# A two-graph residual and graph-attention kernel: the order of its middle and its tail, and where graph 0's outputs and the x part of the gate are made

## The chip, the cores and the metric

The kernel runs on all 8 cores of one Trainium2 chip; each core works on its own two graphs and nothing passes between cores. The metric is the device time in microseconds of the slowest core. A core has four engines that compute, each with its own queue worked off in order: TensorE (PE, matmuls and transposes), VectorE (DVE), ScalarE (ACT) and GpSimd (POOL). SyncE (SP) issues most of the DMAs. Engines wait for one another through semaphores.

## The reference

Sixteen graphs of 512 nodes with 128 features; per core two of them, called graph 0 and graph 1.

```python
def L0(x, mask, ...):                       # per graph
    h = relu(bn1(conv1(x^T)));  h = bn2(conv2(h))          # conv2 has 17 taps over the nodes
    x_conv = relu(h + x^T)^T
    s = x @ w_se.T + b_se                                   # 3 columns
    A = exp(-(|s_n|^2 + |s_m|^2 - 2 s_n.s_m)) * mask
    x_nmp = A @ relu(x @ w_msg.T + b_msg)
    gi = concat(x_conv, x_nmp) @ w_ih.T + b_ih;  gh = x @ w_hh.T + b_hh
    r = sigmoid(gi_r + gh_r);  z = sigmoid(gi_z + gh_z)
    n = tanh(gi_n + r * gh_n)
    return (1 - z) * n + z * x
x = layernorm(x + L0(x, adj))
def L1(x, adj, ...):
    z = x @ W.T + bW;  e = leaky(ai_n + aj_m)               # two columns of z give ai, aj
    att = softmax(concat(where(adj > 0, e, -9e15), sink))   # over m
    return att[:, :, :n] @ z
x = layernorm(x + L1(x, adj))
```

## The kernel before

Every tile has 128 partitions. In the first layer features lie on the partitions and the 512 nodes in a row; in the second, nodes lie on the partitions in four chunks of 128 (`c` 0 to 3). The gates of graph 0 are worked as one part (k = 0), those of graph 1 as two halves of the nodes (k = 1, 2). A helper's arguments are (graph), (graph, chunk) or (part).

Each engine's program is a list of calls written by hand, and its queue has that order; nothing reorders it. A call's helper first waits for the semaphores it needs, so an instruction that waits holds up all that stands behind it on its engine.

First layer. `conv1` and `h_out` make h1. The second convolution is split into even and odd nodes: `conv2_shared` (nine taps with summed weights), `conv2_even` (nine) and `conv2_odd` (eight), each tap three matmuls of 256 columns on high and low parts. `message` gives the messages and three columns, from which GpSimd's `distance_columns` makes the tile uv; `uv_turn` transposes it, ScalarE's `U_out` and `V_out` copy it, `distances(g, c)` are matmuls on them into two banks in turn, `exp_dist` on ScalarE evacuates them to E, `mask_AT` multiplies with the adjacency, `aggregate` sums. A bank of `distances` is free when the exponential two chunks before has read it. `hidden_gate`, `rz_sums` (x and aggregate part), `conv_rz`, `n_sum` and `conv_n` are the gates' matmuls. Then come tr and tz (`r_gate`, `z_gate` on ScalarE, tanh of half the argument), q1 and q2 (`n_hidden`, `n_sum` on VectorE), nn (`n_gate`, ScalarE), 3 + tz (`z_gate_3`, ScalarE), x_part (`x_times`, GpSimd), n_part (`n_times`) and y (`y_sum`, VectorE).

Second layer. `y_turn` and `z_product` read y on TensorE; `norm_stats`, `norm_moments`, `norm_var` (VectorE) and `norm_scale` (GpSimd, a power) give the norm's scale; `x1_out(k)` on ScalarE writes the normed x out of the banks of y^T, `z_scaled` or `z_rows` write z. `z_columns` gives ai and aj, `aj_everywhere` spreads aj over a bank, `edges` (VectorE, L985) adds the mask and takes a row minimum, `row_least` and `row_negative` make the row's shift, `leaky` and `exp_scores` (ScalarE) make the weights. `p_turn(g, c)` transposes a chunk of them on TensorE, `p_out` copies it to pT, `attention(g, c)` multiplies with z. `second_sum(g, c)` (VectorE) divides, adds x1 and writes y2; `out_stats`, `out_moments`, `out_var`, `out_scale` (GpSimd), `out_shift` and `output` are the last norm; SyncE stores.

Buffers that both graphs use in turn tie the order of the tail. y2, mv2 and rstd2 hold one graph at a time: `second_sum(1, c)` waits for `output(0, c)` and `out_scale(1, c)` for all four. The transposed weights of graph 1's chunks 1 and 2 go to the two banks that held its y^T (B_R and B_Z), and `p_turn` waits for the x1 of every part of its graph (L1287 to L1288, `for k in parts_of[g]: pe.wait_ge(s[f"x1_done{k}"], 1)`); of graph 1 these are `x1_out(1)` and `x1_out(2)`. `attention(1, c)` waits for all four `second_sum(0, c)`.

## Time and profile before

| | |
|---|---|
| median of 2 runs | 85.1 us (84.97 to 85.23) |
| the profiled execution | 85.79 us |
| its span, slowest core (core 0) | 84.0 us (all cores 82.4 to 84.0) |
| TensorE matmul, busy | 72.3 us (86%) |
| VectorE | 51.7 us (62%) |
| ScalarE | 47.4 us (56%) |
| GpSimd | 33.0 us (39%) |
| granted clock of TensorE, mean of a core | 0.985 to 1.000 |

The span is the time from the first to the last instruction of the core; the execution's own time has the launch and the end around it. Busy shares are means over the span. A group in the timeline begins at its first instruction's start, and "idle before" says how long the engine had nothing and what ended that. Back-to-back instructions overlap by about 0.1 us, since one starts before the last has drained.

### The profile page before, as it was taken

To read this page: it belongs to the slowest core of one execution; us is meant where nothing else is said; L and a number is where in the kernel's file an instruction comes from. 1 tells how busy PE (TensorE), PEld (TensorE's weight loads), DVE (VectorE), ACT (ScalarE), POOL (GpSimd) and SP (SyncE) were. 2 spreads that over 40 slices of the span, in tenths; PEclk is the share of its full clock that TensorE was granted. 3 is DMA by queue.
4 is the path that set the end of the run, shared out by engine and by line. 5 is a ranking of instruction groups with operands and counts; after the bars stand their busy time and mean duration, and the time that the engine had idled before them with its cause. 6 is when DMAs were issued, how large, how long until landed. Compare 5 with 4: busy or idle time off the path is not lost. (4 is left out here: it accounts for less than half of the span.)

```text
span 84.0 us, 1440 instructions; the slowest of 8 cores (82.4 to 84.0 us)
## 1 busy us (share of the span) xinstructions
PE 72.3 (86%) x404; PEld 54.0 (64%) x405; DVE 51.7 (62%) x171; ACT 47.4 (56%) x94; POOL 33.0 (39%) x64
## 2 busy tenths in 40 slices
PE   4849999989999996899999999999969889589700
PEld 1127767867874761434999946999848778387600
DVE  1000995599899390045787785081399796929980
ACT  2324695056470842578603478951995899799400
POOL 5043999996047098009304100000330623040370
PEclk9999999999999999999999999999999999999998
DMA  1999999999993000000000000000000000000024
GB/s 9 223 200 265 214 256 387 258 303 279 317 356 137 26 4 0 4 0 0 4 8 0 0 0 0 0 0 0 0 0 0 8 0 4 0 0 0 30 95 125
DMA packets 4647, 7.37 MB, mean 88 GB/s; under 512 B 416, under 2 KB 1952, under 8 KB 4640
## 3 DMA queue, kind: packets, MB, share of 16 engines
q1 hardware_dynamic: 4352, 7.15, 29.7%
q10 hardware_dynamic: 288, 0.14, 0.6%
q8 instruction: 3, 0.05, 0.2%
q14 instruction: 4, 0.03, 0.1%
HBM read 6.76 MB, written 0.52 MB: 87 GB/s over the span
## 5 line engine op out<-in xcount | busy, mean ns | idle before, releaser
L1145 PE MATMUL bank<-hh,wh 128*128 128x256 f32 x43 | 13.2, 307 | 0.0
L1146 PE MATMUL bank<-hl,wh 128*128 128x256 f32 x43 | 12.1, 281 | 0.0
L1147 PE MATMUL bank<-hh,wl 128*128 128x256 f32 x43 | 12.1, 281 | 0.0
L1308 PE MATMUL bank<-z,attention_space 128*128 128x128 f32 x64 | 8.2, 280 | 1.2 <-ACT attention_space L579 1.1
L1145 PEld LDWEIGHTS bank<-hh,wh 128*128 128x128 f32 x43 | 8.1, 188 | 1.5 <-issue 1.5
L1308 PEld LDWEIGHTS bank<-z,attention_space 128*128 128x128 f32 x64 | 7.6, 191 | 1.9 <-ACT attention_space L579 1.3
L363 POOL TENSOR_TENSOR x_part<-tz,xT 128x256 f32<-128x256 f32 (+1 forms) x3 | 2.8, 922 | 14.8 <-ACT tz L539 14.8
L1146 PEld LDWEIGHTS bank<-hl,wh 128*128 128x128 f32 x43 | 8.1, 189 | 0.2 <-issue 0.2
L1147 PEld LDWEIGHTS bank<-hh,wl 128*128 128x128 f32 x43 | 8.1, 189 | 0.0
L1247 PE MATMUL bank<-AT,msg 128*128 128x512 f32 x16 | 7.2, 592 | 0.0
L613 ACT ACTIVATE attention_space<-attention_space,z_att 128x512 f32<-128x512 f32 x8 | 5.7, 719 | 1.4 <-DVE amin L985 1.3
L787 DVE SCALAR_TENSOR_TENSOR q<-tr,ghb 128x256 f32<-128x256 f32 (+1 forms) x3 | 1.5, 512 | 7.3 <-ACT tr L523 7.3
L410 POOL TENSOR_TENSOR rstd<-var_eps,half_power 128x1 f32<-128x1 f32 (+1 forms) x5 | 3.3, 675 | 6.9 <-DVE var_eps L945 6.9
L492 ACT ACTIVATE E<-bank 128x512 f32<-128x512 f32 x8 | 4.4, 593 | 2.5 <-PE bank L1184 2.5
L561 ACT ACTIVATE attention_space<-attention_space,neg_max 128x512 f32<-128x512 f32 x8 | 5.7, 714 | 0.2 <-issue 0.2
L1001 DVE TENSOR_TENSOR attention_space<-attention_space 128x512 f32<-128x512 f32 x2 | 1.4, 688 | 7.1 <-DMA attention_space<-weights_dram 7.1
L1317 PE MATMUL bank<-blank 128*128 128x512 bf16 x12 | 4.4, 504 | 1.5 <-DVE blank L710 1.2
L373 POOL TENSOR_TENSOR rstd<-var_eps,half_power 128x2 f32<-128x2 f32 (+1 forms) x3 | 2.8, 930 | 6.8 <-DVE var_eps L832 6.7
L985 DVE CUSTOM_DVE_ANT_0 attention_space<-adj_in,bank 128x512 f32<-128x512 f32 x8 | 5.3, 680 | 0.2
L1295 PE MATMUL bank<-ident,attention_space 128*128 128x128 f32 x32 | 4.6, 277 | 0.2
L889 DVE TENSOR_TENSOR AT<-E,adjT 128x512 f32<-128x512 f32 x7 | 4.7, 688 | 0.0
L1247 PEld LDWEIGHTS bank<-AT,msg 128*128 128x128 f32 x16 | 2.9, 190 | 2.9 <-issue 2.9
(142 smaller groups left out, 178.9 us busy)
## 6 DMA issues: line engine op xcount, KB each, us to landing
...
```

The costliest lines, as they stand in the source:

```text
L492: act.activation(E[:, c % 2, :], (B_A, B_B)[c % 2][:], ACT.Exp).then_inc(s["E_done"], 1)
L561: act.activation(scores[:, c, :], scores[:, c, :], ACT.Exp, bias=neg_max[:, c:c + 1], accum_out=row_sum[:, c:c + 1]).then_inc(s["p_done"], 1)
L613: act.activation(scores[:, c, :], ajm[:, c, :], ACT.Prelu, bias=z_att[:, c, AI:AI + 1], scale=-1.0, alpha=ALPHA).then_inc(s["e_done"], 1)
L889: dve.tensor_tensor(AT[:, c, :], E[:, c % 2, :], adjT[:, g, c, :], ALU.mult).then_inc(s[f"AT_done{c}"], 1)
L985: dve.tensor_tensor_reduce(out=ajm[:, c, :], in0=no_edge[:, g, c, :], in1=AJ_BANK[g][:], scale=1.0, scalar=3.0e38, op0=ALU.add, op1=ALU.mi ...
L1145: pe.matmul(out, w[0], r[0], start=start, stop=False)
L1146: pe.matmul(out, w[0], r[1], start=False, stop=False)
L1147: return pe.matmul(out, w[1], r[0], start=False, stop=stop)
L1247: last = pe.matmul(B_A[:], msg[:, c, :], AT[:, c, :], start=c == 0, stop=c == C - 1)
L1295: last = pe.transpose(chunk(P_BANK[g][c], m), scores[:, c, m * P:(m + 1) * P], ident[:])
L1308: last = pe.matmul(chunk(OUT_BANK[g][c], c), pT[:, c, m * P:(m + 1) * P], z[:, g, m, :], start=m == 0, stop=m == C - 1)
L1317: pe.matmul(bank[:], blank[:, 0:P], blank[:], start=True, stop=True)
```

## The change

Graph 0's four outputs are written by GpSimd (a subtraction and a product with two scalars per row) and no longer by ScalarE; `out_shift` and its tile are gone, and GpSimd's queue has the four outputs ahead of graph 1's `out_scale`. `z_gate_3`, `x_times` on GpSimd and their tile are gone; x_part = (tz + 3) · x is one VectorE instruction. pT of graph 1's chunks 0 and 1 is copied by VectorE. `rz_sums` is split into `rz_hidden` (x part) and `rz_messages` (aggregate part), with `conv_rz` between them for graph 0; the bank of `p_turn(1, 2)` changes from B_Z, which holds the y^T of part 2, to B_D; the keep-warm matmuls are gone. Every engine's list has a new order. The helper `p_turn` waits for both `x1_done` of graph 1 ahead of every chunk, as before. Not in the diff below: VectorE's earlier calls up to n_sum(0), where the shared sum, centre_W, messages(1, 1) and the convolution sum come earlier and x_low(1) later; and TensorE's convolution of graph 0, where uv_turn(0) comes ahead of it, message(1, 1) ahead of the aggregate, and the distances after 4, 8 and 11 taps; ScalarE's h_out(1) comes ahead of exp_dist(0, 2).

```diff
--- before.py
+++ after.py
...
-        P_BANK = [(B_C, B_D, B_C, B_D)] * (G - 1) + [(B_C, B_R, B_Z, B_A)]
+        P_BANK = [(B_C, B_D, B_C, B_D)] * (G - 1) + [(B_C, B_R, B_D, B_A)]
...
+            def output(g, c):
+                pool.wait_ge(s["rstd2_done"], C * g + c + 1)
+                pool.tensor_scalar(out_sb[:, g, c, :], y2[:, c, :], mv2[:, c, 0:1], rstd2[:, c:c + 1],
+                                   ALU.subtract, ALU.mult).then_inc(s[f"out_done{g}"], 1)
 
 
             setup()
@@ -420,18 +416,19 @@
             fold_gate_biases()
             h_difference(1)
             weights_low("hh")
+            distance_columns(1)
             edge_mask(1, 1)
-            distance_columns(1)
             mask_AT(1, 1)
-            x_times(0)
             norm_scale(0)
-            x_times(1)
-            x_times(2)
             norm_scale(1)
             norm_scale(2)
             z_biased(1)
             z_biased(2)
             out_scale(0, 0, 4)
+            output(0, 0)
+            output(0, 1)
+            output(0, 2)
+            output(0, 3)
             out_scale(1, 0, 1)
...
+            message_relu(1)
             W_out()
             hidden_n(0)
-            message_relu(1)
             U_out(1)
             V_out(1)
             r_gate(0)
+            z_gate(0)
             exp_dist(1, 0)
+            n_gate(0)
             exp_dist(1, 1)
-            z_gate(0)
-            z_gate_3(0)
-            n_gate(0)
             exp_dist(1, 2)
             exp_dist(1, 3)
             hidden_n(1)
@@ -666,42 +652,34 @@
             exp_scores(0, 0)
             exp_scores(0, 1)
             exp_scores(0, 2)
+            leaky(0, 3)
             conv_relu(1)
-            leaky(0, 3)
+            exp_scores(0, 3)
             sink_exp(0)
             z_gate(1)
             r_gate(1)
-            z_gate_3(1)
+            n_gate(1)
+            z_gate(2)
             r_gate(2)
-            z_gate(2)
-            n_gate(1)
-            z_gate_3(2)
+            p_out(0, 0)
             n_gate(2)
-            exp_scores(0, 3)
             p_out(0, 1)
-            p_out(0, 0)
             p_out(0, 2)
             p_out(0, 3)
             z_scaled(1)
             x1_out(1)
-            x1_out(2)
+            z_scaled(2)
             leaky(1, 0)
             leaky(1, 1)
-            z_scaled(2)
             exp_scores(1, 0)
             exp_scores(1, 1)
             leaky(1, 2)
-            p_out(1, 0)
             leaky(1, 3)
-            p_out(1, 1)
             exp_scores(1, 2)
             sink_exp(1)
             exp_scores(1, 3)
-            output(0, 0)
-            output(0, 1)
+            x1_out(2)
             p_out(1, 3)
-            output(0, 2)
-            output(0, 3)
 
...
+            def x_times(k):
+
+                g, at = PARTS[k][0], nodes(k)
+                dve.wait_ge(s["tz_done"], k + 1)
+                if g:
+                    dve.wait_ge(s["y_done"], parts_to[g - 1])
+                dve.scalar_tensor_tensor(out=x_part[:, at], in0=tz[:, at], scalar=3.0, in1=xT[:, g, at], op0=ALU.add,
+                                         op1=ALU.mult).then_inc(s["x_part_done"], 1)
 
...
+            n_sum(0)
             mask_AT(1, 0)
-            n_sum(0)
+            x_times(0)
             n_times(0)
             y_sum(0)
             mask_AT(1, 2)
@@ -1055,24 +1037,24 @@
             row_negative(0, 1)
             row_least(0, 2)
             row_negative(0, 2)
-            conv_sum_up(1)
             edges(0, 3)
             row_least(0, 3)
             row_negative(0, 3)
-            denominator(0, 0, 2)
-            inverse(0, 0, 2)
+            conv_sum_up(1)
+            denominator(0, 0, 4)
+            inverse(0, 0, 4)
             n_hidden(1)
             n_sum(1)
+            x_times(1)
+            n_times(1)
             n_hidden(2)
+            y_sum(1)
             n_sum(2)
-            n_times(1)
-            y_sum(1)
+            x_times(2)
+            norm_stats(1)
             n_times(2)
             y_sum(2)
-            norm_stats(1)
-            denominator(0, 2, 4)
             norm_moments(1)
-            inverse(0, 2, 4)
             norm_var(1)
             norm_stats(2)
             norm_moments(2)
@@ -1085,35 +1067,32 @@
             out_stats(0, 0)
             edges(1, 0)
             edges(1, 1)
-            out_moments(0, 0)
             row_least(1, 0)
             row_least(1, 1)
-            second_sum(0, 1)
             row_negative(1, 0)
-            second_sum(0, 2)
             row_negative(1, 1)
-            out_stats(0, 1)
-            out_stats(0, 2)
-            out_moments(0, 1)
-            second_sum(0, 3)
-            out_moments(0, 2)
             edges(1, 2)
             edges(1, 3)
             row_least(1, 2)
+            row_least(1, 3)
+            row_negative(1, 2)
+            row_negative(1, 3)
+            second_sum(0, 1)
+            second_sum(0, 2)
+            p_out(1, 0)
+            out_stats(0, 1)
+            out_stats(0, 2)
+            p_out(1, 1)
+            second_sum(0, 3)
             out_stats(0, 3)
-            row_negative(1, 2)
+            out_moments(0, 0)
+            out_moments(0, 1)
+            out_moments(0, 2)
+            p_out(1, 2)
             out_moments(0, 3)
-            row_least(1, 3)
             out_var(0, 0, 4)
-            row_negative(1, 3)
-            denominator(1, 0, 1)
-            denominator(1, 1, 2)
-            denominator(1, 2, 3)
-            inverse(1, 0, 1)
-            inverse(1, 1, 2)
-            out_shift(0, 0, 4)
-            inverse(1, 2, 3)
-            p_out(1, 2)
+            denominator(1, 0, 3)
+            inverse(1, 0, 3)
             denominator(1, 3, 4)
             second_sum(1, 0)
             inverse(1, 3, 4)
...
-            def rz_sums(k, gates):
-
+            def rz_hidden(k, gates):
 
                 g, at = PARTS[k][0], nodes(k)
                 pe.wait_ge(split["hh"], 1)
-                pe.wait_ge(gates_loaded, 16)
-                pe.wait_ge(s["xn_done"], g + 1)
+                pe.wait_ge(s[f"xl_done{g}"], 1)
                 for a in gates:
                     if RZ[k][a].tensor.name == B_R.name:
                         pe.wait_ge(s["conv_sum_done"], g + 1)
                     else:
                         pe.wait_ge(s["x_shared_done"], g + 1)
                     three(RZ[k][a], weight(HH + a), [p[:, at] for p in x_parts(g)], a == 0 or g < G - 1, False)
-                    pe.matmul(RZ[k][a], gate_w[:, IH_MSG + a, :], xn[:, at], start=False, stop=False)
+
+            def rz_messages(k, gates):
+
+                g, at = PARTS[k][0], nodes(k)
+                pe.wait_ge(gates_loaded, 16)
+                pe.wait_ge(s["xn_done"], g + 1)
+                for a in gates:
+                    last = pe.matmul(RZ[k][a], gate_w[:, IH_MSG + a, :], xn[:, at], start=False, stop=g < G - 1)
+                if g < G - 1:
+                    last.then_inc(s["rz_mm"], 1)
 
             def conv_rz(k):
 
                 g, at = PARTS[k][0], nodes(k)
+                pe.wait_ge(gates_loaded, 16)
                 pe.wait_ge(s["xc_done"], g + 1)
                 for a in (0, 1):
-                    last = pe.matmul(RZ[k][a], gate_w[:, IH_CONV + a, :], xc[:, at], start=False, stop=a > 0 or g < G - 1)
-                last.then_inc(s["rz_mm"], 1)
+                    last = pe.matmul(RZ[k][a], gate_w[:, IH_CONV + a, :], xc[:, at], start=False, stop=g == G - 1 and a > 0)
+                if g == G - 1:
+                    last.then_inc(s["rz_mm"], 1)
 
...
                 if c >= 2 and g < G - 1:
                     pe.wait_ge(s[f"pT_done{c - 2}"], g + 1)
+                elif c == 2:
+                    pe.wait_ge(s["ajm_done"], C * (g + 1))
                 if g and c == 0:
                     pe.wait_ge(s["pT_done2"], g)
                 for m in range(C):
...
             turn_W()
             hidden_gate(0)
-            rz_sums(0, (0,))
-            rz_sums(0, (1,))
+            rz_hidden(0, (0, 1))
+            conv_rz(0)
+            rz_messages(0, (0, 1))
             uv_turn(1)
-            conv_rz(0)
+            n_sum(0)
+            conv_n(0)
             distances(1, 0)
             distances(1, 1)
-            n_sum(0)
-            conv_n(0)
+            conv2_shared(1, 0, 1)
             distances(1, 2)
             distances(1, 3)
-            conv2_shared(1, 0, 3)
-            conv2_shared(1, 3, 6)
+            conv2_shared(1, 1, 6)
             conv2_shared(1, 6, EVEN)
             y_turn(0)
...
-            rz_sums(2, (0, 1))
-            rz_sums(1, (0, 1))
+            rz_hidden(2, (0, 1))
+            rz_messages(2, (0, 1))
+            rz_hidden(1, (0, 1))
+            rz_messages(1, (0, 1))
             conv_rz(1)
-            conv_rz(2)
             n_sum(1)
             conv_n(1)
+            conv_rz(2)
             n_sum(2)
             conv_n(2)
             p_turn(0, 0)
-            p_turn(0, 1)
             y_turn(1)
             z_product(1)
+            p_turn(0, 1)
             y_turn(2)
             z_product(2)
             p_turn(0, 2)
             p_turn(0, 3)
             attention(0, 0)
             aj_everywhere(1)
-            keep_warm(0)
             attention(0, 1)
             attention(0, 2)
             attention(0, 3)
             p_turn(1, 0)
             p_turn(1, 1)
             attention(1, 0)
+            p_turn(1, 2)
             attention(1, 1)
-            p_turn(1, 2)
             p_turn(1, 3)
             attention(1, 2)
             attention(1, 3)
```

TensorE, middle, from the first gate's aggregate part on: before, with uv the distance columns of graph 1, xn the aggregate, xc the convolution, V,U the distances.

```order
L1231 MATMUL bank<-xn,gate_w 128x512
L1145 MATMUL bank<-xh,wh 128x512
L1146 MATMUL bank<-xl,wh 128x512
L1147 MATMUL bank<-xh,wl 128x512
L1231 MATMUL bank<-xn,gate_w 128x512
L1172 MATMUL bank<-ident,uv 48x128 x4
L1238 MATMUL bank<-xc,gate_w 128x512 x2
L1184 MATMUL bank<-V,U 128x512 x2
L1388 MATMUL bank<-xn,gate_w 128x512
L1394 MATMUL bank<-xc,gate_w 128x512
L1184 MATMUL bank<-V,U 128x512 x2
L1145 MATMUL bank<-hh,wh 128x256
```

The change, from within the second gate's x part on:

```order
L1125 MATMUL bank<-xl,wh 128x512
L1126 MATMUL bank<-xh,wl 128x512
L1225 MATMUL bank<-xc,gate_w 128x512 x2
L1215 MATMUL bank<-xn,gate_w 128x512 x2
L1151 MATMUL bank<-ident,uv 48x128 x4
L1374 MATMUL bank<-xn,gate_w 128x512
L1380 MATMUL bank<-xc,gate_w 128x512
L1163 MATMUL bank<-V,U 128x512 x2
L1124 MATMUL bank<-hh,wh 128x256
L1125 MATMUL bank<-hl,wh 128x256
L1126 MATMUL bank<-hh,wl 128x256
L1163 MATMUL bank<-V,U 128x512 x2
```

The convolution part (xc) now stands ahead of the aggregate part (xn), the turn of uv behind both; the gate n's two products come right behind the turn, and between the two pairs of distances stands the first of the nine shared taps.

ScalarE, middle, graph 0's gates (tr, tz, nn) and graph 1's distance exponentials (E), before:

```order
L568 ACTIVATE U<-bank 16x512
L485 ACTIVATE V<-bank 16x512
L523 ACTIVATE tr<-bank,gru_half 128x512
L492 ACTIVATE E<-bank 128x512 x2
L531 ACTIVATE tz<-bank,gru_half 128x512
L539 ACTIVATE tz<-tz,three_col 128x512
L546 ACTIVATE nn<-q,cols 128x512
L492 ACTIVATE E<-bank 128x512 x2
```

and in the change:

```order
L559 ACTIVATE U<-bank 16x512
L482 ACTIVATE V<-bank 16x512
L520 ACTIVATE tr<-bank,gru_half 128x512
L529 ACTIVATE tz<-bank,gru_half 128x512
L489 ACTIVATE E<-bank 128x512
L537 ACTIVATE nn<-q,cols 128x512
L489 ACTIVATE E<-bank 128x512 x3
```

One exponential of graph 1, not two, stands ahead of nn, and 3 + tz is gone.

ScalarE, tail, from graph 1's x1 on (x is x1; of attention_space, with z_att leaky, with neg_max exp_scores, from a bank the copy to pT), before:

```order
L622 ACTIVATE x<-bank,shift,rstd 128x128 x4
L613 ACTIVATE attention_space<-attention_space,z_att 128x512 x2
L593 ACTIVATE z<-bank,rstd 128x128 x2
L561 ACTIVATE attention_space,row_sum<-attention_space,neg_max 128x512 x2
L613 ACTIVATE attention_space<-attention_space,z_att 128x512
L579 ACTIVATE attention_space<-bank 128x512
L613 ACTIVATE attention_space<-attention_space,z_att 128x512
L579 ACTIVATE attention_space<-bank 128x512
L561 ACTIVATE attention_space,row_sum<-attention_space,neg_max 128x512
L553 ACTIVATE sink<-neg_max,sink_col 128x4
L561 ACTIVATE attention_space,row_sum<-attention_space,neg_max 128x512
L583 ACTIVATE out_sb<-y,shift,rstd 128x128 x2
```

and in the change, from z_scaled(1) on:

```order
L580 ACTIVATE z<-bank,rstd 128x128 x2
L609 ACTIVATE x<-bank,shift,rstd 128x128 x2
L580 ACTIVATE z<-bank,rstd 128x128 x2
L600 ACTIVATE attention_space<-attention_space,z_att 128x512 x2
L552 ACTIVATE attention_space,row_sum<-attention_space,neg_max 128x512 x2
L600 ACTIVATE attention_space<-attention_space,z_att 128x512 x2
L552 ACTIVATE attention_space,row_sum<-attention_space,neg_max 128x512
L544 ACTIVATE sink<-neg_max,sink_col 128x4
L552 ACTIVATE attention_space,row_sum<-attention_space,neg_max 128x512
L609 ACTIVATE x<-bank,shift,rstd 128x128 x2
L570 ACTIVATE attention_space<-bank 128x512
```

The second half of x1, x1_out(2), went from ahead of graph 1's leaky to behind its last exponential; two copies and the outputs are gone from here.

VectorE, tail, from row_negative(1, 2) and (1, 3) on in the change (y<-bank,rden,x is second_sum, COPY the copy to pT, mv<-stats out_moments):

```order
L950 SCALAR_TENSOR_TENSOR neg_max<-u_min 128x1 x2
L848 SCALAR_TENSOR_TENSOR y<-bank,rden,x 128x128 x2
L895 COPY attention_space<-bank 128x512
L853 BN_STATS stats<-y 128x6 x2
L895 COPY attention_space<-bank 128x512
L848 SCALAR_TENSOR_TENSOR y<-bank,rden,x 128x128
L853 BN_STATS stats<-y 128x6
L857 BN_AGGR mv<-stats 128x2 x3
L895 COPY attention_space<-bank 128x512
L857 BN_AGGR mv<-stats 128x2
L931 TENSOR_SCALAR var_eps<-mv 128x4
L918 TENSOR_TENSOR den<-row_sum,sink 128x3
```

Here second_sum(0, 3) stands behind the copies of pT(1, 0) and pT(1, 1), and the last moments of graph 0 behind that of pT(1, 2). Before, the copies of the first two were not on this engine and second_sum(0, 1) stood behind two of the four mask passes.

## Rows read from the trace of the kernel before

**Rows 1.** Busy time by stretch: length, each engine, granted clock, DMA share, GB/s.
```profile
39.40:54.60 15.20, 15.20 (x106) 13.16 (x106) 9.67 (x36) 8.69 (x18) 2.63 (x2) 1.00 0.01 2
...
68.00:78.00 10.00, 8.61 (x64) 7.22 (x64) 7.61 (x41) 9.11 (x22) 1.74 (x2) 1.00 0.00 1
```

**Rows 2.** The chain that ended last, one piece: start us, us, what.
```profile
76.50 0.70 DVE attention_space L909
```

**Rows 3.** Timeline, TensorE, middle: start, us, group, [idle before <- releaser].
```profile
18.36 0.73 PE L1184 MATMUL bank<-V,U 16*128 16x512 f32 x2 [0.23 <-ACT U L568]
...
28.63 0.48 PE L1145 MATMUL bank<-xh,wh 128*128 128x512 f32 x1
...
33.89 0.60 PE L1172 MATMUL bank<-ident,uv 128*48 128x128 f32 x4 [1.06 <-issue]
...
34.32 1.88 PE L1238 MATMUL bank<-xc,gate_w 128*128 128x512 f32 x4
...
39.36 0.39 PE L1145 MATMUL bank<-hh,wh 128*128 128x256 f32 x1
...
42.67 0.60 PE L1257 MATMUL bank<-ident,y 128*128 128x128 f32 x4
```

**Rows 4.** Timeline, ScalarE, middle.
```profile
34.52 0.59 ACT L568 ACTIVATE U<-bank 16x512 fp32r<-16x512 f32 x1 [2.55 <-PE bank L1172]
...
36.24 0.69 ACT L523 ACTIVATE tr<-bank,gru_half 128x512 f32<-128x512 f32 x1 [0.52 <-PE bank L1238]
...
39.60 0.72 ACT L546 ACTIVATE nn<-q,cols 128x512 f32<-128x512 f32 x1 [0.37 <-DVE q L796]
```

**Rows 5.** Timeline, VectorE, from 16 to 64 us.
```profile
16.64 2.85 DVE L893 TENSOR_TENSOR xl<-xT,xh 128x512 fp32r<-128x512 f32 x1
...
36.96 0.69 DVE L787 SCALAR_TENSOR_TENSOR q<-tr,ghb 128x512 f32<-128x512 f32 x1 [5.26 <-ACT tr L523]
...
60.63 0.42 DVE L796 TENSOR_TENSOR q<-q,bank 128x256 f32<-128x256 f32 x1 [0.48 <-PE bank L1394]
...
63.48 0.43 DVE L813 TENSOR_TENSOR y<-x_part,nn 128x256 f32<-128x256 f32 x1
```

**Rows 6.** Timeline, ScalarE, tail.
```profile
66.80 1.53 ACT L622 ACTIVATE x<-bank,shift,rstd 128x128 f32<-128x128 f32 x4
...
68.42 1.34 ACT L613 ACTIVATE attention_space<-attention_space,z_att 128x512 f32<-128x512 f32 x2
...
75.60 0.72 ACT L561 ACTIVATE attention_space<-attention_space,neg_max 128x512 f32<-128x512 f32 x1
...
76.48 0.88 ACT L583 ACTIVATE out_sb<-y,shift,rstd 128x128 f32<-128x128 f32 x2
```

**Rows 7.** Timeline, TensorE, tail.
```profile
68.37 2.84 PE L1308 MATMUL bank<-z,attention_space 128*128 128x128 f32 x24
...
71.32 1.38 PE L1295 MATMUL bank<-ident,attention_space 128*128 128x128 f32 x8
```

**Rows 8.** Timeline, GpSimd.
```profile
29.22 2.16 POOL L383 TENSOR_SCALAR adj_in<-adj_in 128x512 f32<-128x512 f32 x1 [2.43 <-DMA adj_in<-adj_dram]
...
32.25 0.28 POOL L343 TENSOR_SCALAR uv<-uv 128x24 f32<-128x24 f32 x1
...
67.01 0.72 POOL L402 TENSOR_TENSOR z<-z,rows 128x256 f32<-128x256 f32 x1 [0.49 <-ACT z L593]
...
74.04 1.02 POOL L410 TENSOR_TENSOR rstd<-var_eps,half_power 128x4 f32<-128x4 f32 x1 [2.97 <-DVE var_eps L945]
```

**Rows 9.** Timeline, VectorE, tail.
```profile
73.73 0.17 DVE L945 TENSOR_SCALAR var_eps<-mv 128x4 f32<-128x4 f32 x1
...
77.50 0.35 DVE L862 SCALAR_TENSOR_TENSOR y<-bank,rden,x 128x128 f32<-128x128 f32 x1
...
77.77 0.48 DVE L867 BATCH_NORM_STATS2 stats<-y 128x6 f32<-128x128 f32 x2
```

**Rows 10.** Busy time after TensorE's last matmul, columns as in rows 1.
```profile
79.30:84.00 4.70, 0.00 (x0) 0.00 (x0) 2.22 (x10) 0.00 (x0) 1.98 (x4) 0.94 0.36 112
```

69 lines of the change are left out of this document (20 added, 49 removed).

## The prediction

> **What bounds the kernel now.** I read the busy time by stretch first [rows 1]. TensorE is busy for all of 39.4 to 54.6 us; ScalarE is far from full there. From 68 to 78 us ScalarE is busy 9.1 of 10 us. So the middle is priced by TensorE's queue and its waits, and the tail by the order in which ScalarE, VectorE and TensorE hand work to each other. The chain of waits [rows 2] confirms the tail: graph 1's last transposes wait for ScalarE's exponentials, and VectorE's evacuation of one at 76.50 releases the last attention matmuls, behind which stand only sums and norms. The timelines [rows 3 to 9] give the durations. The profiled execution took 85.79 us around a span of 84.0; the median of the runs is 85.1. I work out a difference on the profile's clock and add it to 85.1.
>
> **Middle, graph 0.** The u/v turn of graph 0 moves ahead of the convolution, so the 0.23 us wait before the distances at 18.36 goes [rows 3]. Of graph 1's message products one pair moves ahead of the aggregate: no more work. TensorE then reaches hidden_gate(0) at 28.63 − 0.23 = 28.40. Before, hidden_gate and both gates' x and aggregate parts ran until the wait of 1.06 that ends at 33.89, and took 4.1 (33.89 − 1.06 − 28.63, less 0.1, since a matmul's end lies that far behind the next one's start). The wait was for uv_turn(1), because its columns on GpSimd stood behind an edge mask of 2.16 us that waited for its DMA [rows 3, 8]. Now the columns come before that mask, and the convolution part (1.88, less the same 0.1: 1.8) stands before uv_turn(1). The turn comes at 28.40 + 4.1 + 1.8 = 34.3, with no wait. TensorE has won 0.23 + 1.06, about 1.3 us of waiting.
>
> It loses that again. ScalarE evacuates U and V ahead of r_gate(0), so U starts 0.63 after the turn as before, at 34.94 (34.52 after 33.89 [rows 3, 4]), V 0.6 later, tr 0.5 after that at 36.04, and with 0.6 for each step (0.59 to 0.72 long, overlapping by 0.1) tz at 36.64 and exp_dist(1,0) from 37.25 to 37.85. Before, both first exponentials ran ahead of the z gate; now exp_dist(1,1) stands behind n_gate(0), which needs VectorE's q2. From tr to q1 it is 0.72 (36.24 to 36.96 [rows 4, 5]); I take the same from q1 to q2 and on to the n gate, both of 0.7 us and a handover: the n gate at 38.20, exp_dist(1,1) 0.63 later, done at 39.4. distances(1,3) needs that bank, and behind it in TensorE's queue are eight of the nine shared taps. They start at 39.87 and take 8 × 0.3675 = 2.94 (nine took 39.36 to 42.67 [rows 3]), so y_turn(0) comes at 42.8 against 42.67: **+0.15**. Waits of 1.3 us are exchanged for one of about 1.0 and for two more breaks in the stream. y(0) itself is ready about 1.2 us earlier, since 3 + tz is no longer made by two engines, but nobody waits for it: TensorE gets to y_turn(0) later. From there to the end of the convolution TensorE has no wait before and gets none, as its inputs from graph 0 come no later than before.
>
> **Middle, graph 1.** z_gate(1) waits for the same matmuls. q2 of the first half waited 0.48 for TensorE before [rows 5] and now doesn't, as n_sum(1) and conv_n(1) stand before conv_rz(2): 60.24 against 60.63, of 0.42; n_gate(1) 60.7 to 61.2. But the second half is late: z_gate(2) and r_gate(2) now stand behind n_gate(1), two steps of 0.4 to 0.5, so tr(2) is done at 61.96, and VectorE has y_sum(1) behind n_hidden(2). q1(2), y(1), q2(2), then n_gate(2) and the two last sums, each of 0.42 to 0.5 with its handover, end with y(2) at 64.66 against 63.91 (63.48 + 0.43 [rows 5]), 0.75 late. Of this 0.3 was waiting on VectorE before (statistics of the first half and two small denominators, now gone from there): leaky(1,0) comes at 68.87 against 68.42 [rows 6], **+0.45**. With the middle's 0.15 it starts at 69.0. The added x_times of VectorE, 0.42 for a half, lie inside this; GpSimd's go.
>
> **Tail: the term that decides.** ScalarE loses graph 0's four outputs and two evacuations of pT (2 × 0.88 [rows 6] and 2 × 0.6), and x1_out(2) goes from ahead of leaky(1,0) to behind exp_scores(1,3). But p_turn(1,0), the first transpose of graph 1's weights, waits for x1_done2: the wait stands in the helper for every chunk, unchanged, although the new bank of chunk 2 leaves x1_out(2)'s bank alone. So all four p_turns now wait for nearly the last thing that ScalarE does:
> - leaky(1,0) 69.0; four leaky at 0.63 (two take 1.34, overlap taken off), four exponentials at 0.71 with their read-outs, the sink 0.19, half of the x1 group of 1.53, 0.77: 6.32, so x1_done2 comes at 75.35 [rows 6].
> - p_turn(1,0) 75.40 (71.32 before [rows 7]). VectorE, which now evacuates it, stands waiting there and gets it 0.62 later (four transposes take 0.60, as at 33.89 [rows 3]): 76.02.
> - In VectorE's queue between this and second_sum(0,3): p_out(1,0) 0.61 (0.70 less the overlap [rows 2]), two statistics 0.39, p_out(1,1) 0.61, then second_sum(0,3) itself 0.35: 77.98 [rows 9].
> - attention(1,0) waits for second_sum(0,3) (y2_done at 4): 78.03. It takes 0.95 (24 passes, three chunks' worth, take 2.84 [rows 7]), p_turn(1,2) stands behind it: 78.98; VectorE p_out(1,2) 79.60 to 80.21.
> - Behind p_out(1,2) stand out_moments(0,3) and out_var(0): 80.45. GpSimd's power follows 0.31 after and takes 1.02 (73.73, 74.04 [rows 8, 9]): 81.78.
> - GpSimd then writes output(0,0) and output(0,1), and second_sum(1,0) and (1,1) wait for them, as they overwrite y2. No row has GpSimd on this form. Between 0.28 (L343, 128x24) and 2.16 (L383, 128x512); a quarter of the latter is 0.54, half of the 0.72 for 128x256 is 0.36 [rows 8]. I take **0.45**: output(0,1) is done at 82.73.
> - second_sum(1,1) 82.78 against 77.50 [rows 9], **+5.3**. From there on order and work are as before.
>
> The keep-warm matmuls that go lay beside a wait and cost nothing in themselves. The other edits (shared_sum, edge masks, centre_W, h_out(1) earlier) sit on VectorE and ScalarE under a full TensorE. If an edge mask or x_low (2.85 [rows 5], where 0.7 is usual for 512 columns) comes out dearer, the 5.26 us for which VectorE waits before 36.96 cover it; without that cover it would cost the 2.85 once more, less the 0.7, 2.2.
>
> Sum: 0.15 + 0.45 enter through leaky(1,0), the rest is the new chain, in all +5.3: 85.1 + 5.3 = **90.4 us**. (On the profiled execution, 91.1.)
>
> **Rivals.**
> - *The relief of ScalarE pays* (the other side). exp_scores(1,3) starts at 69.0 + 4 × 0.63 + 3 × 0.71 + 0.19 = 73.84 instead of 75.60. If x1_out(2) did not hold the transposes, all behind it would come 1.8 earlier: 83.3 us. It decides at the point where x1_out(2) ends: before about 73.8 this holds, and I have it at 75.35. Against it speaks that the wait is written in the code; for it only that the profile shows ScalarE full. 4 in 100.
> - *TensorE's clock falls in the tail.* Before, it waited up to about a microsecond at a time in 68 to 78 us, with the granted clock at 1.00 (2.4 GHz) [rows 1], and the clock fell only after the last matmul, to a mean of 0.94 from there to the end [rows 10]. Now it waits from about 70.0 to 72.7 (attention(0,3) needs second_sum(0,1), which went behind all four mask passes of graph 1 and their eight small ones), from 73.7 to 75.4 and until 78.0, with 0.95 and 0.9 us of work between. At 1.2 GHz the matmul links of the chain (0.62 + 0.95 + 0.62) cost between nothing and 2.2 more; I take 1.1: 91.5. 16 in 100. Here the Trainium skill, page "TensorE: Matmul & The Clock Gate", "Part 4: PE-mode transpose", has a rule: transposes do not count as work in the way that matmuls do. By it the two p_turns would not help to hold the clock, which would put the time at 91.5 rather than 90.4; the transposes of before at full clock [rows 7] stand among matmuls and don't tell.
> - *The middle keeps its 1.3 us.* If exp_dist(1,1) is not what distances(1,3) waits for, the gain goes through to the tail: 89.1. 10 in 100.
> - *Only TensorE's chain counts.* If GpSimd's outputs lie beside other work after all, the end is set by attention(1,3): p_turn(1,2) 78.98, attention(1,1), p_turn(1,3) 80.4, p_out(1,2) 80.2, then two attentions of 0.95 until 82.7, against 79.3, from where TensorE has nothing more [rows 10]: +3.4, 88.5. 6 in 100.
>
> **The numbers.** The chain as worked out has 62 in 100 and its own range is 89.5 to 91.3 (0.3 for each of the middle and the gates, 0.3 less to 0.6 more for the outputs). With the clock case above and the kept microsecond below, the range is **88.8 to 92.3**. 2 in 100 remain for something that makes up for all of it. A change of 2% (1.7 us) is about what can be told from none. Faster 0.04, same 0.02, slower 0.94.
>
> **What would show it.** In the profile after: p_turn(1,0) (128x128 transposes, L1285) released by ScalarE's x1 at about 75.4, with TensorE idle ahead of it; VectorE's first pT copy waiting for TensorE for some 3 us from 73.0; second_sum(1,0) waiting for GpSimd's out_sb at about 82.3; a wait of about 1 us before distances(1,3) at 38.4 and none before uv_turn(1); exp_scores(1,3) near 73.8. A first transpose of graph 1 near 71 to 72 us would prove me wrong, and outputs on GpSimd of well over 0.5 us each would make it slower than the range.

## The result, and the profile after

| | before | after |
|---|---|---|
| median | 85.38 us (84.97 to 86.03, 10 runs) | **96.56 us** (95.74 to 97.22, 11 runs) |
| ratio | | 1.1287, 95% interval 1.1238 to 1.1336 |
| profiled execution, span of the slowest core | 85.79, 84.0 (core 0) | 97.1, 95.3 (core 6) |
| mean granted clock of a core | 0.985 to 1.000 | 0.903 to 0.929 |

The change costs 11.2 us. The forecast was +5.3, 90.4 us with a range from 88.8 to 92.3: the direction was right, the size was missed by 5.9, and the time lies outside the range. Medians are over all executions; ratios, here and below, are over those in which the cores of neither die ran slow.

The page of after, busy tenths in 40 slices of 2.38 us, and the granted clock in tenths of full speed:

```profile
PE   5699999999999998599999999996797138699400
PEclk9999999999999999855799999999999965556997
```

The second row is the surprise: half clock (1.2 instead of 2.4 GHz) in the middle, from about 40 to 46 us, and again in the tail. Windows of the slowest core (6) follow, with the columns of [rows 1], whose two windows had 1.00 for the clock, the last number but two.

```profile
39.40:54.60 15.20, 14.84 (x78) 12.77 (x79) 10.13 (x35) 4.98 (x11) 3.01 (x2) 0.78 0.01 2
...
76.00:80.00 4.00, 2.38 (x15) 2.22 (x16) 0.26 (x1) 2.41 (x8) 0.00 (x0) 0.64 0.00 0
80.00:84.00 4.00, 2.73 (x13) 2.36 (x12) 2.18 (x9) 0.00 (x0) 0.00 (x0) 0.50 0.00 0
84.00:88.00 4.00, 4.00 (x24) 4.00 (x23) 1.40 (x6) 0.60 (x1) 1.93 (x3) 0.58 0.00 0
```

**Middle.** TensorE's timeline answers to [rows 3] (L1151 is the u/v turn, L1163 the distances, L1124 to L1126 a shared tap, L1245 y_turn(0)):

```profile
34.38 0.60 PE L1151 MATMUL bank<-ident,uv 128*48 128x128 f32 x4
...
37.65 0.35 PE L1124 MATMUL bank<-hh,wh 128*128 128x256 f32 x1 [0.29 <-ACT tz L529]
...
39.76 0.76 PE L1163 MATMUL bank<-V,U 16*128 16x512 f32 x1 [1.09 <-ACT E L489]
...
42.53 0.41 PE L1124 MATMUL bank<-hh,wh 128*128 128x256 f32 x1
42.75 0.41 PE L1125 MATMUL bank<-hl,wh 128*128 128x256 f32 x1
42.96 0.41 PE L1126 MATMUL bank<-hh,wl 128*128 128x256 f32 x1
...
45.73 0.93 PE L1245 MATMUL bank<-ident,y 128*128 128x128 f32 x4
```

The order's part is as forecast: no wait before the u/v turn, which comes at 34.38 (forecast 34.3), and one of 1.09 before distances(1,3). But the taps behind it follow each other at 0.21 us a matmul where before they took 0.12, so y_turn(0) comes at 45.73 and not at 42.8. The clock had fallen by the end of the wait: the product at 39.76 takes 0.76 where core 5's takes 0.47. Core 5 of the same execution has the same wait of 1.09 and kept its clock, 1.00 from 39.4 to 46. This is its y_turn(0), and its span is the shortest of the eight (92.1 us):

```profile
42.84 0.60 PE L1245 MATMUL bank<-ident,y 128*128 128x128 f32 x4
```

So the forecast of 42.8 for y_turn(0) holds on the one core whose clock held, though with some luck: this core runs 0.28 ahead of core 6, and that covers an exponential that came later than forecast. From distances(1,3) to y_turn(0) it is 3.36 us on core 5, 4.84 to 4.87 on cores 0, 1, 2 and 4 (0.74 to 0.77 from 39.4 to 46), and 5.97 or 5.98 on cores 3, 6 and 7 (0.50 to 0.52).

**Tail**, core 6. ScalarE, then TensorE (L1285 p_turn, L1298 attention), then VectorE (L895 p_out, L848 second_sum), then GpSimd; they answer to [rows 6 to 9].

```profile
76.92 0.71 ACT L552 ACTIVATE attention_space<-attention_space,neg_max 128x512 f32<-128x512 f32 x1
...
77.62 0.79 ACT L609 ACTIVATE x<-bank,shift,rstd 128x128 f32<-128x128 f32 x2
```

```profile
75.86 1.13 PE L1298 MATMUL bank<-z,attention_space 128*128 128x128 f32 x8 [2.69 <-DVE y L848]
78.61 1.94 PE L1285 MATMUL bank<-ident,attention_space 128*128 128x128 f32 x8 [1.62 <-ACT attention_space L552]
81.82 2.05 PE L1298 MATMUL bank<-z,attention_space 128*128 128x128 f32 x8 [1.27 <-DVE y L848]
83.66 1.06 PE L1285 MATMUL bank<-ident,attention_space 128*128 128x128 f32 x4
```

```profile
79.74 0.69 DVE L895 COPY attention_space<-bank 128x512 f32<-128x512 f32 x1 [3.76 <-PE bank L1285]
...
88.02 0.35 DVE L848 SCALAR_TENSOR_TENSOR y<-bank,rden,x 128x128 f32<-128x128 f32 x1 [1.64 <-POOL out_sb L406]
...
88.81 0.35 DVE L848 SCALAR_TENSOR_TENSOR y<-bank,rden,x 128x128 f32<-128x128 f32 x1 [0.37 <-POOL out_sb L406]
```

```profile
85.96 1.02 POOL L401 TENSOR_TENSOR rstd<-var_eps,half_power 128x4 f32<-128x4 f32 x1 [13.03 <-DVE var_eps L931]
87.09 3.14 POOL L406 TENSOR_SCALAR out_sb<-y,mv,rstd 128x128 f32<-128x128 f32 x4
```

Every link that the prediction named is here in its order. p_turn(1,0) starts 0.2 behind the end of x1_out(2) (77.62 + 0.79); the row names the exponentials of L552 as what came last, but the last of those, with its read-out, ended at 77.72. On core 5 it starts at 75.37, against 75.40 forecast. From it to second_sum(1,1) it is 10.20 us on both cores, against 7.38 forecast. The eight transposes take 1.94 us, eight attention products 2.05 (at full clock 1.13, in the first row), and an output of GpSimd 0.785 (four in 3.14).

### The profile page after: what moved, and what is told of

Same layout as the page of the kernel before. It is cut to its first block, busy times and chain, and to the rows that moved or that the text cites. A ratio compares the mean times of both kernels' runs of the same rounds, so it can differ in the third digit from the quotient of the medians.

```text
span 95.3 us, 1417 instructions; the slowest of 8 cores (92.1 to 95.3 us)
## 1 busy us (share of the span) xinstructions
PE 78.1 (82%) x402; PEld 60.3 (63%) x402; DVE 52.6 (55%) x168; ACT 43.3 (45%) x85; POOL 34.1 (36%) x65
## 4 chain that ended last, share of the span: by engine, by line
PE 56%; DVE 12%; issue 10%; DMA 7%; POOL 5%; ACT 4%; SPq 1%; POOLq 1%; DVEq 0%; ACTq 0%
PE bank L1124 9%; PE bank L1125 8%; PE bank L1126 7%; PE bank L1235 7%; DMA attention_space<-weights_dram 7%; PE bank L1215 4%; POOL out_sb L406 3%; PE bank L1298 3%; PE bank L1285 3%; PE bank L1225 3%; PE bank L1163 2%; PE bank L1346 2%; POOL rstd L401 2%; PE bank L1257 2%; PE bank L1245 2%
## 5 line engine op out<-in xcount | busy, mean ns | idle before, releaser
L1124 PE MATMUL bank<-hh,wh 128*128 128x256 f32 x43 | 14.4, 334 | 0.3 <-ACT tz L529 0.3
L1298 PE MATMUL bank<-z,attention_space 128*128 128x128 f32 x64 | 10.2, 318 | 4.0 <-DVE y L848 4.0
L1125 PE MATMUL bank<-hl,wh 128*128 128x256 f32 x43 | 13.2, 306 | 0.0
L1126 PE MATMUL bank<-hh,wl 128*128 128x256 f32 x43 | 13.1, 306 | 0.0
L1298 PEld LDWEIGHTS bank<-z,attention_space 128*128 128x128 f32 x64 | 9.5, 231 | 4.5 <-issue 4.5
L1124 PEld LDWEIGHTS bank<-hh,wh 128*128 128x128 f32 x43 | 9.2, 215 | 2.2 <-issue 2.2
L1125 PEld LDWEIGHTS bank<-hl,wh 128*128 128x128 f32 x43 | 9.3, 215 | 0.2 <-issue 0.2
L1126 PEld LDWEIGHTS bank<-hh,wl 128*128 128x128 f32 x43 | 9.2, 215 | 0.0
L570 ACT ACTIVATE attention_space<-bank 128x512 f32<-128x512 f32 x5 | 2.9, 596 | 10.7 <-PE bank L1285 10.7
L1285 PE MATMUL bank<-ident,attention_space 128*128 128x128 f32 x32 | 6.3, 348 | 1.6 <-ACT attention_space L552 1.6
L1285 PEld LDWEIGHTS bank<-ident,attention_space 128*128 128x128 f32 x32 | 5.2, 184 | 1.9 <-ACT attention_space L552 1.8
L552 ACT ACTIVATE attention_space<-attention_space,neg_max 128x512 f32<-128x512 f32 x8 | 5.7, 709 | 0.0
L895 DVE COPY attention_space<-bank 128x512 f32<-128x512 f32 x3 | 2.1, 686 | 6.3 <-PE bank L1285 6.3
```

The lines of the kernel that those rows point to most:

```text
L552: act.activation(scores[:, c, :], scores[:, c, :], ACT.Exp, bias=neg_max[:, c:c + 1], accum_out=row_sum[:, c:c + 1]).then_inc(s["p_done"], 1)
L1124: pe.matmul(out, w[0], r[0], start=start, stop=False)
L1125: pe.matmul(out, w[0], r[1], start=False, stop=False)
L1126: return pe.matmul(out, w[1], r[0], start=False, stop=stop)
L1285: last = pe.transpose(chunk(P_BANK[g][c], m), scores[:, c, m * P:(m + 1) * P], ident[:])
L1298: last = pe.matmul(chunk(OUT_BANK[g][c], c), pT[:, c, m * P:(m + 1) * P], z[:, g, m, :], start=m == 0, stop=m == C - 1)
```

## The experiments

All times are medians; the kernel before ran beside each, at 85.4 to 86.1 us, and the ratios are to it. It stood (runs named by their first two characters) at 85.4 to 85.5 beside after, m1, m2, t1, t2, d1, b6 and b7, and at 86.0 to 86.1 beside c1, t3, t4 and b1 to b5. Between kernels of different groups a difference of medians can therefore be off by some 0.6 us, and the ratios are the safer comparison. My theory: the order costs the forecast 5.3, and the rest is half clock in both places, with dearer outputs on GpSimd. The rivals: the waits alone cost the 11 us and the clock lies beside them; or the narrow products bring the clock down wherever they stand; or one holder (x1's wait, graph 0's sums, GpSimd) explains the tail. "Blank matmuls" are the kernel's own keep-warm matmuls on zeros, which add no result; `fill(bank, n, wait)` issues n of them in TensorE's queue, behind the wait that it is given.

**What the clock costs.** Middle filled:

```diff
             distances(1, 2)
+            fill(B_C, 5, ("msg_raw_done", 2 * G))
             distances(1, 3)
```

> The changed kernel with five matmuls on a blank tile (128x512, bf16, 0.22 us each) into an unused bank between distances(1, 2) and distances(1, 3), so that TensorE has work in the wait, which stays as long. Theory A (idleness lets the clock fall): the clock stays at 2.4 GHz, the taps take 0.12 again, total 93.4 us, with the wait for ScalarE's exponential still there. Theory B (the wait itself and its length is what costs): no change, 96.6 us.

**94.44 us** (ratio 1.103, 1.097 to 1.108): 2.1 less by blank work alone, since the wait remains (on its slowest core distances(1,3) starts at 39.85, 5.40 behind the u/v turn; in after it is 5.38). All eight cores show 1.00 from 39.4 to 46, and y_turn(0) is 2.5 earlier than in after. The time is 1.0 above the 93.4 that I expected: the taps give back 2.5 and not 3.1, and after's profiled execution, from which I had the 3.1, lies 0.5 above its median.

```profile
43.25 0.60 PE L1245 MATMUL bank<-ident,y 128*128 128x128 f32 x4
```

Tail filled: 12, 7 and 5 blank matmuls ahead of attention(0,3), p_turn(1,0) and attention(1,0).

> The changed kernel with matmuls on a blank tile in three waits of the tail: 12 before attention(0, 3), 7 before p_turn(1, 0), 5 before attention(1, 0). Theory A (the clock fell in the tail because TensorE was idle from 73 to 79 us but for one attention): the clock stays, p_turn(1, 0) to its consumer takes 0.6 instead of 1.1, attention(1, 0) 0.95 instead of 1.85, p_turn(1, 2) 0.6 instead of 1.1, in all 1.9 less: 94.6 us. Theory B (the tail's chain is bound by the other engines' queues): no change, 96.6 us.

**94.91** (1.111, 1.103 to 1.119), 1.65 less. The granted clock is 1.00 from 72 to 84 on all eight cores. On the slowest (5), p_turn(1,0) to second_sum(1,1) shrinks from 10.20 to 8.40:

```profile
78.78 1.06 PE L1285 MATMUL bank<-ident,attention_space 128*128 128x128 f32 x8 [0.21 <-issue]
...
81.52 1.13 PE L1298 MATMUL bank<-z,attention_space 128*128 128x128 f32 x8 [0.60 <-DVE y L848]
```

```profile
87.18 0.35 DVE L848 SCALAR_TENSOR_TENSOR y<-bank,rden,x 128x128 f32<-128x128 f32 x1 [0.37 <-POOL out_sb L406]
```

Both at once:

> After's kernel with the blank matmuls of m2_fill_middle and of t2_fill_tail together, every order and wait as in after. Theory A (the clock's part is the sum of the two, and the order's part is what my prediction had worked out): 96.56 less 2.1 less 1.65 = 92.8 us, the granted clock 1.00 from 34 to 88 us on all cores. Rival B (filling one place helps the other anyway, since the records of both lie on the same path): 94 us or more.

**93.31** (1.093, 1.088 to 1.099): 3.25 of the 11.2 are the clock's (3.0 by the ratios), a little less than the sum of the two; I had expected 92.8. The slowest core has 1.00 in every window from 0 to 84 us. Its p_turn(1,0) comes at 76.06 and its second_sum(1,1) at 84.45, against 75.40 and 82.78 forecast: at full clock the forecast is short by 0.66 up to the turn and by 1.0 behind it, the outputs' part of it 0.67 (two, each 0.335 dearer). Its span is 7.0 above before's, its median 7.9. Of this difference 0.56 is the choice of the profiled execution (before's lies 0.41 above its median, this one's 0.15 below), and the rest is time outside the spans (2.16 here, 1.79 before).

**What makes the clock fall in the middle.** The wait removed by ScalarE's order:

```diff
             exp_dist(1, 0)
-            n_gate(0)
             exp_dist(1, 1)
+            n_gate(0)
```

> The changed kernel (96.56 us) with one call moved on ScalarE: exp_dist(1, 1) goes ahead of n_gate(0) again. Theory A (the wait of 1.09 us before distances(1, 3) lets TensorE's clock fall, and the eight shared taps at 1.2 GHz cost about 3.1 us more): the wait goes and the clock stays, y_turn(0) at about 41.7 instead of 45.9, total 92.3 us. Theory B (the clock falls there for another reason, such as the narrow distance products or all cores together): only the wait goes, 95.4 us, and the taps stay at 0.21 us each matmul.

**94.26** (1.100, 1.094 to 1.107), between the two forecasts. The wait of 1.09 is gone and only the 0.29 is left, yet four of the eight cores (0, 1, 4, 7) fall to half clock:

```profile
39.40:46.00 6.60, 6.60 (x46) 6.47 (x45) 5.08 (x15) 1.28 (x2) 0.81 (x1) 0.81 0.01 2
```

That is core 0. My theory A had the wait of 1.09 as the cause. It can't be the whole of it: without it the clock still falls on half of the cores. The next kernel adds to this edit a change of TensorE's order, three more taps ahead of distances(1,2) and (1,3):

```diff
-            conv2_shared(1, 0, 1)
+            conv2_shared(1, 0, 4)
             distances(1, 2)
             distances(1, 3)
-            conv2_shared(1, 1, 6)
+            conv2_shared(1, 4, 6)
```

> After's kernel with the middle's two waits both covered: exp_dist(1,1) stands ahead of n_gate(0) on ScalarE, and on TensorE three more of graph 1's shared taps are put ahead of distances(1,2) and (1,3), so that the wait for the exponentials has wide products in front of it. Theory A (the clock falls in the middle where waits and narrow products stand together): no wait over 0.4 us between 34 and 43, clock full on every core, y_turn(0) at about 41.9 us where after has 45.9, time about 92.5 us. Rival B (the narrow products alone bring the clock down wherever they stand): four or more cores show half clock between 39 and 47, time about 94 us, as in m1_exp_first. Tail unchanged for both.

**93.46** (1.088, 1.082 to 1.095), 1.0 above what I expected, though the kernel before stood 0.6 higher beside it too. All cores have 1.00 from 34 to 54.6, and y_turn(0) is 0.36 earlier than it was before (42.67). On its slowest core (4):

```profile
39.40:46.00 6.60, 6.50 (x48) 5.69 (x47) 6.06 (x15) 1.78 (x4) 1.90 (x2) 1.00 0.02 4
```

```profile
42.31 0.66 PE L1245 MATMUL bank<-ident,y 128*128 128x128 f32 x4
```

m1_exp_first and c1_spread keep TensorE equally busy from 34 to 39.4, 5.10 or 5.11 of 5.40 us on every core, with the same wait of 0.29 and the same narrow products. They differ in what stands between the two pairs of 16-row products: one tap (three wide matmuls) or four. So neither the narrow products by themselves nor the idle time alone decides here. In the profiled executions four cores of m1_exp_first lose their clock with the 16-row products close together, seven with the wait of 1.09 added (after), and with blank matmuls in that wait (m2_fill_middle) none. No run moved the 48-row turn, so its part stays open, and so does why one core falls and another doesn't. The middle's whole price is 96.56 − 93.46 = 3.1 us (3.5 by the ratios), and about 8 are left for graph 1's gates and the tail.

**What holds the tail.** p_turn waits for the first half of x1 alone:

```diff
-                for k in parts_of[g]:
-                    pe.wait_ge(s[f"x1_done{k}"], 1)
+                pe.wait_ge(s[f"x1_done{parts_of[g][0]}"], 1)
```

> The changed kernel with p_turn of graph 1 waiting for x1_out(1) alone; the bank of x1_out(2) is not written by it any more. Theory A (x1_out(2) holds the transposes, and behind it second_sum(0, 1) is next, which attention(0, 3) waits for until 75.9): p_turn(1, 0) at 77.0 instead of 78.6, 94.9 us if the clock falls again, 93.1 if it stays. Rival (attention(0, 3) and the links behind p_out(1, 0) set the tail, x1_out(2) lies beside them): under 0.5 us, 96.1 or more. The prediction's rival, that all of ScalarE's relief comes through once this wait is gone, would give over 3 us less.

**94.56** (1.103, 1.095 to 1.110), near theory A with half clock. On the slowest core (7) the turn of graph 1 comes 1.03 behind the start of attention(0,3), which itself waits for second_sum(0,1), put behind all the mask passes:

```profile
74.54 1.23 PE L1297 MATMUL bank<-z,attention_space 128*128 128x128 f32 x8 [2.69 <-DVE y L848]
75.57 1.91 PE L1284 MATMUL bank<-ident,attention_space 128*128 128x128 f32 x8
```

So a second hold stands close behind the first. To lift it too, graph 0's sums and statistics go among graph 1's mask passes, as before's kernel has them, with the three p_outs behind:

```diff
             row_least(1, 1)
+            second_sum(0, 1)
             row_negative(1, 0)
+            second_sum(0, 2)
...
             row_negative(1, 3)
-            second_sum(0, 1)
-            second_sum(0, 2)
             p_out(1, 0)
```

> After's kernel with graph 1's p_turn waiting for the first half of x1 alone (as t1_no_x1_wait) and VectorE's second sums and statistics of graph 0 placed among graph 1's mask passes, as before's kernel has them, so that the copies of P^T and graph 0's outputs no longer stand behind one another. Theory A (with the x1 wait gone, what holds graph 1's copies and sums is the row of graph 0's sums behind the mask passes): p_turn(1,0) at about 74 us, p_out(1,0) at once behind it, graph 0's outputs on GpSimd done by 81 us, second_sum(1,1) at about 78 plus 3.4 from the middle = 81 to 82, time 87 to 89 us. Rival B (GpSimd's outputs or attention space stay the bound): second_sum(1,0) at 84.9 as in t1_no_x1_wait, time 94 to 95 us.

**89.35** (1.038, 1.031 to 1.045): 5.2 below the kernel with the x1 edit alone (5.5 by the ratios). On its slowest core the turn is at 74.11 and second_sum(1,1) at 80.93. On c1_spread's middle the two edits come together (b1_middle_and_tail), and then the early sums alone (b4_x1_wait_back):

> c1_spread's middle and t3_sums_early's tail together. If the 11.2 us are two separate amounts (middle 3 to 4, tail 7 to 8), this gives back both: 83 to 85.5 us, at or below the kernel before (85.4). If they are not additive (the middle's delay was partly hidden in the tail's waits), 86 us or more.

> b1_middle_and_tail with the wait for the second half of x1 given back to p_turn(1,0). The price of x1_out(2)'s late place by itself, with the sums of graph 0 out of the way: x1(2) ends at about 76.1 us, p_turn(1,0) starts then instead of at 71.1, and attention(1,0) after turn and copy at about 78 instead of 74.67. Theory A (the two placements are each enough to delay the tail): +2.5 to +3.5 us over b1, 89.6 to 90.6 us. Rival B (the wait costs little once the sums are early, as it gave only 2.0 in t1_no_x1_wait): under +1.5, 88.6 or less.

With both, **87.10** (1.014, 1.008 to 1.020); with the x1 wait given back, **91.15** (1.064, 1.056 to 1.071). So in a sound middle the sums alone give 93.46 − 91.15 = 2.3, and the x1 wait behind them 4.05 (4.2 by the ratios), more than the 2.5 to 3.5 that I expected; in after's order it gave 2.0. TensorE waits almost 5 us for it:

```profile
75.74 1.94 PE L1285 MATMUL bank<-ident,attention_space 128*128 128x128 f32 x8 [4.97 <-ACT attention_space L552]
```

b1_middle_and_tail missed its 83 to 85.5. On its slowest core (3) the turn stands ready at about 72, but VectorE makes the first copy behind the masks, at 73.92. Before, ScalarE made it. TensorE waits 2.25, and from 72 to 80 us six cores have 0.79 in the mean and spans of 84.5 to 85.8; the two that keep 1.00 have 83.3 and 83.7:

```profile
74.67 1.54 PE L1297 MATMUL bank<-z,attention_space 128*128 128x128 f32 x8 [2.25 <-DVE attention_space L895]
```

**The outputs on GpSimd.** y2, its moments and 1/sigma doubled, so that graph 1's sums don't wait for them:

```diff
-        y2 = sb("y2", [P, C, D])
+        y2 = sb("y2", [P, G, C, D])
...
-                if g:
-                    dve.wait_ge(s[f"out_done{g - 1}"], c + 1)
```

> After's kernel with a second set of y2, its moments and 1/sigma, one for each graph, so that graph 1's second sums do not wait for graph 0's outputs on GpSimd. Theory A (the four outputs of 0.785 us are the last link of the tail): second_sum(1,0) at about 86.3 us instead of 88.0 and the time 1.5 to 2 us down, 94.6 to 95.1 us. Rival B (the chain of turns, copies and attention ends there anyway): less than 0.5 us down, 96.1 us or more.

**96.33** (1.116, 1.106 to 1.126): 0.2 less by the medians, 1.1 by the ratios, whose intervals overlap, so the time alone doesn't part the two theories; theory A's 1.5 to 2 is reached by neither. The traces do part them. From p_turn(1,0) to the end of the last output it is 14.38 us in after (78.61 to 92.99) and 14.09 here (78.71 to 92.80). second_sum(1,1) comes 1.95 earlier, at 86.86, but graph 1's powers stand on GpSimd behind the four outputs, and VectorE waits for them:

```profile
87.18 3.14 POOL L404 TENSOR_SCALAR out_sb<-y,mv,rstd 128x128 f32<-128x128 f32 x4
90.29 2.12 POOL L399 TENSOR_TENSOR rstd<-var_eps,half_power 128x1 f32<-128x1 f32 x4
```

```profile
90.89 0.35 DVE L895 TENSOR_SCALAR out_sb<-y,mv,rstd 128x128 f32<-128x128 f32 x1 [0.44 <-POOL rstd L399]
```

So the outputs hold the end in two ways: in after by y2, where two of them count, and here through GpSimd's queue, where all four (3.14) stand ahead of the powers.

**Can this order win?** From b1_middle_and_tail on: p_out(1,0) ahead of edges(1,3); or 6 blank matmuls ahead of attention(1,0); or both (with 4).

> b1_middle_and_tail with one edit: p_out(1,0) ahead of edges(1,3) on VectorE instead of behind the mask passes. Theory A: attention(1,0) starts at about 73.2 instead of 74.67, exp(1,3) 0.6 us later than in b1; time 0.5 to 1.5 us under b1's 87.1, 85.6 to 86.6. Rival B (exp(1,3) sets the end): 87.1 us or more.

> b1_middle_and_tail with 6 blank matmuls in TensorE's wait ahead of attention(1,0). Granted clock 1.00 between 72 and 80 on every core instead of 0.66 to 0.91. If the clock is what keeps b1 above its expected 83 to 85.5 us: 0.7 to 1.0 us under b1, 86.1 to 86.4. If not: 86.9 or more.

> b3_turn_copy_early with 4 blank matmuls in TensorE's wait ahead of attention(1,0). If what b3 (85.9) and b5 (85.9) gave over b1 (87.1) adds up, 84.7 to 85.1 us, 1 to 1.5% under the kernel before. If both removed the same half clock: 85.7 or more, equal to before.

**85.92**, **85.92** and **85.03**, with ratios to before of 0.999 (0.994 to 1.003), 1.001 (0.997 to 1.005) and 0.997 (0.993 to 1.001). None beats the kernel before. By the medians each edit gives 1.2 and the two together 2.1, which looks like two losses. But the kernel before stood 0.6 lower beside the third. By the ratios they give 1.3, 1.15 and together 1.5 (each to within some 0.6), which looks like mostly the same loss. The trace with the early copy agrees. It has no blank matmuls, and all eight cores show 1.00 from 72 to 80, so there was no half clock left to fill; this is core 3:

```profile
72.00:80.00 8.00, 4.96 (x40) 4.61 (x40) 7.04 (x33) 4.20 (x10) 5.73 (x8) 1.00 0.10 31
```

Another version has four edits on b1_middle_and_tail: doubled y2, x1_out(2) between exp(1,1) and leaky(1,2), exp(1,2) ahead of leaky(1,3), both copies early; and then 4 blank matmuls as well:

> b1_middle_and_tail with four more edits: y2, its moments and 1/sigma kept for both graphs (t4_two_y2); x1_out(2) in ScalarE's wait between exp(1,1) and leaky(1,2); exp(1,2) ahead of leaky(1,3); and VectorE's first copy of P^T, p_out(1,0), ahead of edges(1,3), the second right behind graph 1's last row pass. In b1's trace attention(1,0) starts at 74.67 only since p_out(1,0) starts at 73.92 behind the mask passes, while the turn is there at 71.8. Theory A (the rest of the loss is those copies' place): attention(1,0) at about 73.2, p_turn(1,2) 74.6, no half clock in the tail, second_sum(1,1) about 79.5, time 85.0 to 85.8 us, equal to the kernel before. Rival B (the leaky, exponentials and turns of chunks 2 and 3 set the end whatever the copies do): 86.5 us or more.

> b2_best with 4 blank matmuls in TensorE's wait ahead of attention(1,0). In b2's trace the slowest core has half clock in 76 to 80 (0.61 in the mean, three attention products in 1.9 us that take 1.06 at full clock) and a span of 86.0, three other cores have full clock there and spans of 83.3 to 83.5. Theory A (b2's 86.65 comes from the cores whose clock falls): clock 1.00 from 72 to 80 on all cores, spans 83.0 to 83.6, time 84.7 to 85.2 us. Rival B (the copies and the outputs of b2 cost more than they give): 85.8 or more.

**86.65** (1.013, 1.007 to 1.020) and **85.71** (1.005, 1.001 to 1.009). Both missed what I expected (85.0 to 85.8 and 84.7 to 85.2). The blank matmuls were worth 0.9 (0.7 by the ratios), but the places themselves brought nothing over b6_copy_early_filled. The profiled executions look alike (slowest spans 83.5 and 83.2 us), but b7_best_filled's was its fastest; over its executions the slowest core's span has a median of 83.9 against 83.2. What makes it longer stays open.

## Why the prediction was right and wrong

- *x1_out(2) holds p_turn(1,0)*: right, at 75.37 on core 5 against 75.40. Given back alone (b4_x1_wait_back against b1_middle_and_tail) this wait costs 4.05 us, in after's own order 2.0, since second_sum(0,1) holds close behind it. The rival "the relief of ScalarE pays" failed where the prediction had put its point: x1_out(2) ends at 75.16 on core 5 and 78.41 on core 6, not before 73.8.
- *Middle, graph 0, "+0.15"*: **this step failed**, with +3.06 measured at y_turn(0). About 2.6 of it is the clock: core 6 less core 5 is 2.89, of which 0.28 is a later start (the distances come at 39.76 and 39.48). I priced eight taps by a row of full clock [rows 3] behind a stretch that I had myself described as one wait "and two more breaks in the stream". I kept the clock for the tail alone, at 16 in 100, and put it at nothing here. The exponential was also 0.3 later than forecast: n gate at 38.41 instead of 38.20, and 0.13 of handover behind the exponential.
- *Middle, graph 1, "+0.45"*: about right. leaky(1,0) is at 72.15, +3.73; the end of the convolution, where VectorE reads it, is at +3.39 (58.21 against 54.82), which leaves 0.34.
- *Tail's chain*: each link is in its place, but **the three matmul links were mis-sized**, priced at full clock in the sum. The turns' links cost 1.13 and 1.10 instead of 0.62 each and attention(1,0) 1.84 instead of 0.95: 1.9 by the clock (t2_fill_tail gave back 1.8 of it on its slowest core). VectorE's copies, the sum, var and power came within 0.1 in each stretch. Measured from the end of the power, the outputs' term is 1.83 instead of 1.00.
- *Rival "the clock falls in the tail"*: it happened; the prediction allowed 0 to 2.2 for it and took half, +1.1; filling gave back 1.65, and core 6's links show 1.9. The granted clock was 0.64 from 76 to 80 and 0.50 from 80 to 84, so p_turn(1,0) did not lift it; neither did the eight ordinary products of attention(1,0) behind it. The Trainium skill, "TensorE: Matmul & The Clock Gate", "Part 4: PE-mode transpose", cited in the prediction, says that transposes don't count as work in the way that matmuls do; the trace does not contradict that, but no run here parts a transpose from the wait ahead of it. In the middle the clock fell on four cores of m1_exp_first (0.76 to 0.81 from 39.4 to 46) with one wait of 0.29 us from 34 to 39.4. The Trainium skill, "TensorE: Matmul & The Clock Gate", "A second HAM failure mode: psum-queue depth-cycling", tells of a kernel that kept losing its clock through frequent very short idle gaps between groups of matmuls; c1_spread has the same 0.29 and lost it on no core, so gaps alone don't explain it here.
- *The other two rivals* did not come: the wait of 1.09 for E stands before distances(1,3), so the middle kept nothing, and second_sum(1,0) and (1,1) wait for GpSimd's out_sb, so not only TensorE's chain counts.
- *Output on GpSimd, 0.45 by scaling*: **failed**, 0.785 measured. It has two scalars for each row and lies above both values that I had scaled, 0.36 and 0.54, from rows that differ from it in columns and in form. The prediction took outputs well over 0.5 for a sign of a time beyond its range; by themselves the two cost 0.67, which would have left it inside.

So the step that failed is the clock: every matmul of the sum was priced at the full clock, in the middle with no rival at all. On core 6's trace: 5.3 as forecast, + 2.6 the middle's clock, + 0.3 the later exponential, + 0.3 that half clock still cost behind y_turn(0), + 1.9 the tail's clock, + 0.8 outputs, + 0.1 for the rest = 11.3, the difference of the spans (95.3 − 84.0).
